# Rearranged norms, added TensorE products and one more returned block in a routed expert layer

**Trace summary.** One profiled execution on the slowest core, in us unless ns is written; L12 is line 12 of the kernel. 1 busy time (PEld: TensorE's weight loads), 2 busy tenths in 40 slices (PEclk: granted clock), 3 DMA queues, 4 the chain that ended last, 5 costly groups with the idle time before them and its releaser, 6 DMA issues.

```text
span 130.5 us, 3493 instructions
## 1 busy us (share of the span) xinstructions
PE 112.7 (86%) x955; PEld 110.4 (85%) x955; DVE 90.1 (69%) x459; ACT 73.9 (57%) x197; POOL 85.6 (66%) x122
## 2 busy tenths in 40 slices
PE   6999998839925999999999999999999999999100
PEld 6989998739914899999999999999999999999000
DVE  0669699899996999299238457645435859894830
ACT  3544539660785964679545665566555455549500
POOL 5973836878787678708787878777787877504510
PEclk9999999999997579999999999999999999999985
DMA  1999999112134352335441534543111391532280
GB/s 20 258 344 387 304 289 255 40 41 66 43 86 91 93 120 63 84 66 138 128 123 40 163 105 134 143 124 111 40 65 40 92 347 52 200 101 85 80 241 0
DMA packets 19281, 16.98 MB, mean 130 GB/s; under 512 B 2320, under 2 KB 16144, under 8 KB 19264
## 3 DMA queue, kind: packets, MB, share of 16 engines
q1 hardware_dynamic: 16272, 11.96, 33.5%
q0 software_dynamic: 2176, 4.42, 9.5%
q10 hardware_dynamic: 816, 0.39, 1.4%
HBM read 10.05 MB, written 6.71 MB: 128 GB/s over the span
## 4 chain that ended last, share of the span: by engine, by line
PE 68%; DVE 14%; POOL 4%; DMA 4%; issue 2%; ACT 2%; POOLq 1%; DVEq 0%; SPq 0%
PE ret_ps L831 26%; PE ret_ps L817 14%; PE u_ps L817 13%; PE ret_ps L708 5%; DVE st L941 3%; PE u_ps L800 2%; DMA xg<-slots_dram 2%; PE ret_ps L743 2%; DMA slots_dram<-rows,slot_of 2%; POOL rstd L532 2%; PE xt_ps L800 2%; POOL slots_dram L549 1%; DVE mv L945 1%; DVE x L955 1%; ACT rows L618 1%
## 5 line engine op out<-in xcount | busy, mean ns | idle before, releaser
L567 POOL DMA_INDIRECT returned_dram<-y,xg x35 | 34.0, 972 | 11.4 <-issue 9.1
L831 PE MATMUL ret_ps<-w,hid_t 128*128 x304 | 40.8, 279 | 0.0
L549 POOL DMA_INDIRECT slots_dram<-rows,slot_of x32 | 31.9, 995 | 13.2 <-issue 8.6
L831 PEld LDWEIGHTS ret_ps<-w,hid_t 128*128 128x128 f32 x304 | 37.8, 196 | 0.0
L817 PE MATMUL u_ps<-xg_t,w_now 128*128 128x128 f32 x160 | 21.7, 280 | 0.5 <-ACT xg_t L653 0.5
L817 PE MATMUL ret_ps<-xg_t,w_now 128*128 128x128 f32 x152 | 21.1, 284 | 0.2 <-ACT xg_t L653 0.2
L817 PEld LDWEIGHTS u_ps<-xg_t,w_now 128*128 128x128 f32 x160 | 20.0, 197 | 0.6 <-issue 0.6
L817 PEld LDWEIGHTS ret_ps<-xg_t,w_now 128*128 128x128 f32 x152 | 19.3, 199 | 0.5 <-issue 0.5
L1282 DVE COPY w_now<-w 128x512 f32 x30 | 13.4, 469 | 6.9 <-issue 5.5
L659 ACT ACTIVATE hid_t<-u_ps 128x512 f32<-128x512 f32 x20 | 11.9, 594 | 10.3 <-PE u_ps L817 10.3
L659 ACT ACTIVATE hid_t<-ret_ps 128x512 f32<-128x512 f32 x19 | 11.3, 595 | 10.3 <-PE ret_ps L817 9.7
(11 more groups left out here) (203 smaller groups left out, 199.7 us busy)
## 6 DMA issues: line engine op xcount, KB each, us to landing
xg<-slots_dram SPq DMA_DIRECT2D x39, 64.5 KB, 2.1
w<-w_dram SPq DMA_DIRECT2D x1, 2048.0 KB, 11.1
yk<-returned_dram SPq DMA_DIRECT2D x3, 512.0 KB, 4.3
x<-x_dram SPq DMA_DIRECT2D x4, 256.0 KB, 5.7
returned_dram<-y,xg POOLq DMA_INDIRECT x35
slots_dram<-pads SPq DMA_DIRECT2D x8, 64.5 KB
slots_dram<-rows,slot_of POOLq DMA_INDIRECT x32, 2.4
yk<-returned_dram SPq DMA_DIRECT2D x2, 256.0 KB, 2.8
```

The lines of the kernel that those rows point to most:

```text
L549: pool.indirect_dma_start(out=slots, out_offset=bass.IndirectOffsetOnAxis(ap=slot_of[:, t, k:k + 1], axis=0), in_=rows[:, t, k, :], in_off ...
L567: pool.indirect_dma_start(out=returned, out_offset=bass.IndirectOffsetOnAxis(ap=xg[i][:, ADDR:ADDR + 1].bitcast(I32), axis=0), in_=y[i][:] ...
L831: mm = pe.matmul(y_of(i), hid_t[i % 2][:, c, :], w2[:, bass.ds(e, 1), c, :].rearrange("p a f -> p (a f)"), start=c == 0, stop=c == FC - 1)
```

**Old kernel.**

| | before |
|---|---|
| median of 3 runs | 132.53 us (131.93 to 132.61) |
| the profiled execution's own time | 132.38 us |
| its span in the profile | 130.5 us |
| TensorE (PE) busy | 112.7 us, 86% |
| VectorE (DVE) | 90.1 us, 69% |
| GpSimd (POOL) | 85.6 us, 66% |
| ScalarE (ACT) | 73.9 us, 57% |
| mean granted TensorE clock | 0.957 of full speed |
| chain that ended last | PE 68%, DVE 14%, POOL 4%, DMA 4% |

**Task.**

```python
def attn(x):                                   # 4 x 512 x 128
    bound = circ_conv(x, bind_key)             # by FFT over the width
    d = sigmoid(decay)
    decay_matrix = where(t >= s, d ** (t - s), 0)
    hologram = einsum('ts,bsd->btd', decay_matrix, bound)
    return x + gate * circ_corr(hologram, unbind_key)

def ffn(x):                                    # 2048 tokens, 8 experts, best 2 of them
    probs = softmax(x @ router_w)
    top_p, top_i = top_k(probs, 2)
    for e in range(8):
        gate_e = sum(where(top_i == e, top_p, 0))
        out += gate_e * (gelu(x @ w1[e]) @ w2[e])    # 128 -> 512 -> 128
    return out

x = x + layernorm(attn(layernorm(x)))
x = x + layernorm(ffn(layernorm(x)))
```

**Modification.** Nothing is changed in what is computed. Seven products on zeros are added to TensorE's program behind the ranks of the third sequence, and the first warming has 11 products in place of 14. On VectorE the scan that makes the decay matrix stands behind the mixing copies, the statistics of the second sequence are interleaved with the choice of the first, the first shift of the third norm moves over from GpSimd, and the join of the third piece stands ahead of the finishing of the first. On GpSimd several negated means and shifts go. The third norm's rows of the last sequence move from steps 6 and 7 of ScalarE's loop to steps 4 and 5 ("fourth norm": that of the fourth sequence), its final norms of tiles 4 to 11 to steps 35 to 38, and the final norm of tiles 12 and 13 is done in two steps, centring and scaling. Three blocks are kept in place of four, so GpSimd sends 36.

```diff
...
 
 KEPT_TILES = (TILES - 2, TILES - 1)
-SENT = BLOCKS - 4
+SENT = BLOCKS - 3
 KEPT = tuple(range(SENT, BLOCKS))
 PIECES = ((0, 4), (4, 8), (8, 12), (12, 14), (14, 16))
...
 LAST_TILE = TILES - 1
 BY_ACT = ((4, 8), (8, 12), (12, 14))
-NORMED_EARLY = (range(4, 7), range(7, 8))
+NORMED_BEFORE = {35: range(4, 5), 36: range(5, 6), 37: range(6, 7)}
+NORMED_BEHIND = {37: range(7, 11), 38: range(11, 12)}
 KEPT_PIECE = len(PIECES) - 1
 assert blocks_before(12) >= FIRSTS[2] + E and SENT >= blocks_before(KEPT_TILES[0]) and KEPT_TILES == tuple(range(*PIECES[-1]))
...
 EVICT_ACT = tuple(range(0, 9)) + tuple(range(30, BLOCKS))
 EVICT_DVE = tuple(range(9, 30))
-SEL_AT = dict(zip((27, 28, 29), KEPT))
+SEL_AT = dict(zip((28, 29), KEPT))
 GATE_ROWS_AT = 26
 FIX_FROM = 12
 EARLY_SEGS = len(EARLY_PHASES) * E
 LATE_SEGS = len(LATE_PHASES) * E
-WARMING = 14
+WARMING = 11
 WARMING_AGAIN = 20
+WARMING_LAST = 7
 RANKED_AFTER = 3
 W1_DEEP = 12
...
 W1_AHEAD = 3
 GROUP = 8
-NORMED_AT = ((2, 0, 0), (2, 1, 1), (3, 0, 6), (3, 1, 7))
+NORMED_AT = ((2, 0, 0), (2, 1, 1), (3, 0, 4), (3, 1, 5))
 EXP_FROM = 15
 LOG2E = 1.4426950408889634
...
                     pool.tensor_scalar(ve[n][:, first:end], mv[n][:, first:end, 1], EPS, 1.0, ALU.add, ALU.mult) \
                         .then_inc(eps_added[n], 1)
-                if n == 2 or (first, end) in BY_ACT:
-                    to = neg_mean[:] if n == 2 else neg_mean3[:, first:end]
-                    pool.tensor_scalar(to, mv[n][:, first:end, 0], -1.0, 0.0, ALU.mult, ALU.add) \
+                if n == 3 and (first, end) == BY_ACT[1]:
+                    pool.tensor_scalar(neg_mean3[:, first:end], mv[n][:, first:end, 0], -1.0, 0.0, ALU.mult, ALU.add) \
                         .then_inc(eps_added[n], 1)
                     asked[n] += 1
...
             one_over_std(0, CHUNKS * (SEQS - 1), TILES)
             one_over_std(2, 0, CHUNKS)
-            pool.wait_ge(rstd_done[2], 1)
-            pool.tensor_tensor(out=shift3[:, 0:CHUNKS], in0=neg_mean[:], in1=rstd[2][:, 0:CHUNKS], op=ALU.mult) \
-                .then_inc(shift3_first, 1)
             one_over_std(1, CHUNKS, 2 * CHUNKS)
             pool.wait_ge(consts, 7)
...
             for first, end in PIECES[2:]:
                 one_over_std(3, first, end)
-                if (first, end) in BY_ACT:
+                if (first, end) == BY_ACT[1]:
                     pool.wait_ge(rstd_done[3], BY_ACT.index((first, end)))
                     pool.tensor_tensor(out=shift4[:, first:end], in0=neg_mean3[:, first:end],
...
             fetch(1)
             gelu(0)
+            fetch(2)
             rows_out(1)
-            fetch(2)
             for i in range(BLOCKS):
                 if i + 2 < BLOCKS:
...
                     if i == at:
                         normed(s, half)
+                normed_back(NORMED_BEFORE.get(i, ()))
                 if i + 1 < BLOCKS:
                     gelu(i + 1)
-                if i == BLOCKS - 2:
-                    normed_back(NORMED_EARLY[0])
-                if i == BLOCKS - 1:
-                    normed_back(NORMED_EARLY[1])
+                normed_back(NORMED_BEHIND.get(i, ()))
                 if i in EVICT_ACT:
                     act.wait_ge(down_mm, i + 1)
...
                     act.activation(x1[:, t, :], x1[:, t, :], ACT.Identity, bias=shift2[:, t:t + 1], scale=1.0) \
                         .then_inc(x1_fixed, 1)
-            normed_back(range(NORMED_EARLY[1].stop, BY_ACT[-1][1]))
+            first, end = BY_ACT[-1]
+            act.wait_ge(aggr_done[3], end)
+            act.activation(neg_mean3[:, first:end], mv[3][:, first:end, 0], ACT.Copy, scale=-1.0).then_inc(negated, 1)
+            act.wait_ge(negated, 1)
+            for t in range(first, end):
+                act.activation(ffn[:, t, :], ff[:, t, :], ACT.Identity, bias=neg_mean3[:, t:t + 1], scale=1.0) \
+                    .then_inc(centred_by_act, 1)
+            act.wait_ge(centred_by_act, end - first)
+            act.wait_ge(rstd_done[3], 2)
+            for t in range(first, end):
+                act.activation(ffn[:, t, :], ffn[:, t, :], ACT.Copy, scale=rstd[3][:, t:t + 1]).then_inc(normed_by_act, 1)
             act.wait_ge(out_done, 1)
             act.dma_start(out_tiles[0], done[:, 0:CHUNKS, :]).then_inc(stored, 16)
...
             up(0)
             ranks(2)
+            warm_up(WARMING_LAST, xt_ps[:, 0, 0:P])
             pe.wait_ge(table_done[0], 2)
             pe.wait_ge(w2_loaded, 16)
...
             at = then(dve.tensor_scalar(dtmp[:, 1:2], dtmp[:, 0:1], 1.0, None, ALU.add))
             passed(at)
-            at = then(dve.reciprocal(decay[:], dtmp[:, 1:2]))
-            passed(at)
-            dve.tensor_tensor_scan(decay_m[:], decay[:].broadcast_to([P, SEQ]), delta[:], 0.0, ALU.mult, ALU.add) \
-                .then_inc(decay_done, 1)
+            decayed = then(dve.reciprocal(decay[:], dtmp[:, 1:2]))
             dve.wait_ge(keys_loaded, 32)
             at = then(dve.tensor_reduce(out=key_sum[:, 0:1], in_=hankel[:, 0, :], axis=AX.X, op=ALU.add))
...
             dve.wait_ge(mixw_mm, 1)
             dve.tensor_copy(wide[:, 0:E], mixw_ps).then_inc(mixw_out, 1)
+            passed(decayed)
+            dve.tensor_tensor_scan(decay_m[:], decay[:].broadcast_to([P, SEQ]), delta[:], 0.0, ALU.mult, ALU.add) \
+                .then_inc(decay_done, 1)
             dve.wait_ge(rstd_done[0], 1)
             for c in range(CHUNKS):
...
             chosen_from = residual(0)
             dve.wait_ge(x1_done, CHUNKS)
-            run(choose(0, chosen_from), spread(2, 0))
+            run(choose(0, chosen_from), in_turn(spread(2, 0), spread(1, 1)))
             less_top(0)
-            run(spread(1, 1))
+            dve.wait_ge(rstd_done[2], 1)
+            dve.scalar_tensor_tensor(out=shift3[:, 0:CHUNKS], in0=mv[2][:, 0:CHUNKS, 0], scalar=-1.0,
+                                     in1=rstd[2][:, 0:CHUNKS], op0=ALU.mult, op1=ALU.mult).then_inc(shift3_first, 1)
             run(find_slots(0))
             run(exponents(0))
...
                     dve.tensor_scalar(ffn[:, t, :], sel_banks[t], mv[3][:, t, 0:1], None, ALU.subtract) \
                         .then_inc(ff_normed, 1)
-                dve.wait_ge(normed_by_act, 8)
-                add_input(2)
                 dve.wait_ge(normed_by_act, 10)
                 add_input(3)
...
             put_together(1)
             early_one_over_std()
+            put_together(2)
             finish(0)
-            put_together(2)
             dve.wait_ge(normed_by_act, 4)
             add_input(1)
             put_together(3)
+            dve.wait_ge(normed_by_act, 8)
+            add_input(2)
             for t in KEPT_TILES:
                 kept_together(t)
             finish_kept()

...
```

More of the change, by code:

```diff
@@ L159, in build @@
         rstd = [sb(f"rstd{n}", [P, TILES]) for n in range(4)]
-        neg_mean = sb("neg_mean", [P, CHUNKS])
         neg_mean3 = sb("neg_mean3", [P, TILES])
@@ L358, in build @@
         normed_by_act = sem("normed_by_act")
+        negated = sem("negated")
+        centred_by_act = sem("centred_by_act")
         ff_done = sem("ff_done")
```

**Predicted.** Bound from 42 to 117 us by the second block's start, the blocks' rate and the tail; 0.4 + 0.85 + 1.5 + 1.4 = 4.1 us gained, giving 128.4 us, range 126.7 to 130.8.

**Outcome.** The kernel now needs 1.3% less time.

The changed kernel takes 131.03 us (median of 15 runs, 129.74 to 135.38) against 132.61 us before: a ratio of 0.9873, 95% interval 0.9841 to 0.9905, so some 1.7 us less. The ratio leaves out runs over 1.5% above the fastest of their kernel (five of the 15 after, none before), the median is over all. The profiled execution took 130.33 us, with a span of 128.6 us.

What follows compares the result with a forecast made beforehand.

Steps and rivals of the forecast that it cites:

- the front: Everything up to the last block: scan 0.4 us, second sequence 0.85 us and clock 1.5 us, forecast at 2.75 us together.
- the tail's term: Behind the last block: joining the third piece sooner fills VectorE's 1.68 us idle, despite one more send; 1.4 us gain.
- The scan ahead of the key sums: VectorE's head: moving a 1.22 us scan to where VectorE waited gains 0.4 us, as inputs may land late.
- The second sequence: GpSimd sheds two negations and a shift before the releasing norm, statistics interleaved with choosing: all dispatches 0.85 us earlier.
- The clock: TensorE's pause at 42 us: warming avoids slow products costing some 2.6 us; 1.5 us counted after possible losses.
- ScalarE's crowded steps: Steps 4 and 5: the added fourth norm crowds ScalarE and may wait for its shift, reducing the clock's gain.
- The fourth norm's place: In steps 4 and 5 it removes GpSimd's 3.26 us wait, so its backlog of returns won't hold the earlier end back.

**Why the prediction was right in direction and wrong in size.**

The forecast was faster, by 4.1 us to 128.4 us, with a range up to 130.8 us. The kernel became faster, by 1.7 us (ratio 0.9873), and 131.03 us lies above the range.

The forecast had 2.75 us for the front (all that the change does up to the last block: scan, second sequence, clock) and 1.4 us for the tail behind it. With the front alone and the old tail the kernel gains 1.35 us (ratio 0.9898); the tail adds 0.25%, 0.3 us. So about 1.4 us of what is missing lies in the front and 1.1 us in the tail, and had either been as forecast, the time would lie within the range.

**The main cause: one more send at the end.** Keeping three blocks in place of four put a 36th indirect DMA between the last blocks and the end. With four blocks kept and all else as changed the kernel took 129.17 us, ratio 0.9766, so this part alone costs 1.07%, 1.4 us. In the changed kernel's chain the send starts at 113.45 us and lands 3.46 us later, the load of the last piece takes another 2.67 us, and TensorE waits 0.93 us for it. Keeping four blocks is worth much the same with the fourth sequence's norm in its old steps (0.9855 to 0.9758), and 0.7% without the warming (0.9943 to 0.9870), though in these two pairs the intervals overlap. The step that failed is the tail's term: I wrote that one block less is multiplied but that the last transfer waits for one more send, and counted 1.4 us of gain for the tail as a whole. I let the new order of the joins and the later transfer stand as one number. Measured, they are two of about the same size with opposite signs: the new order gains 1.3% (0.9898 with the old tail, 0.9766 with the new order and four kept), the send gives back 1.07%, and 0.25% is left, 0.3 us.

The multiplication that is saved by not keeping a fourth block was never worth that: in the trace it is four instructions that begin 0.22 us apart in pairs, 0.45 us in all.

**The mechanism of the send.** A kept block needs a product behind its eviction. A sent one needs an eviction, an indirect DMA, its landing, a load and its landing, one behind the other, and all of it starts with one of the last blocks. The traces here have 2.25 us from the start of the last send to its landing with four kept, and 3.46 us with three, GpSimd's own instruction of just under 1 us included; why the later one takes longer they don't show. The Trainium skill, DMA: Bandwidth & Descriptors, section "Latency and other measured facts", puts the fixed cost of a DMA at about 2 us, smaller where the memory is lightly loaded.

**The scan ahead of the key sums** was counted at 0.4 us, and this step failed: it gained next to nothing. I feared that the inputs might land late, and they did: the keys land at 6.05 us, when the old order had just ended its scan. In the seven traces with the scan moved the key sum starts between 6.03 and 6.55 us, against 6.12 us before, so the move was worth 0.09 us at most. A wait that stands behind other work doesn't show in a trace until that work is moved. I took it half into account, where the engine's next input had to be looked up.

**The second sequence** was counted at 0.85 us, and here too the step failed. VectorE does start its residual 0.70 us earlier (23.03 against 23.73 us). But the first dispatch starts at 23.75 against 24.03 us, 0.28 us earlier: GpSimd now waits 0.76 us for ScalarE's rows, and ScalarE has not become faster (the operation waited for starts at 23.27 us; before, at 23.21). Most of the gain moved into a new wait on an engine that the change did not help there. The 0.28 us reach the second block, which starts at 42.65 against 42.93 us.

**The clock** was counted at 1.5 us, 2.6 less what ScalarE's crowded steps would take back. That was about right. From the second block's start to the fourth's the changed kernel needs 3.86 us in place of 6.11, 2.25 us less; ScalarE then waits 0.94 us for the shift in step 4, and with the 0.28 us of earlier start 1.58 us arrive at the last block. Without the warming, four blocks kept, the kernel took 130.43 us against 129.17 us: 1.0%, 1.4 us, with intervals that overlap a little. In the trace of that kernel without the warming the last up products start 0.47 us earlier than before and 1.11 us later than in the changed kernel. So most of what the front gains is the warming's: 1.11 us of 1.58 by the traces, and by the ratios 1.4 us, about all of the front's 1.35 us. The granted clock is 0.50, the 1.2 GHz level, behind the 1.60 us pause of the kernel before, and 1.00 throughout 42 to 44 us where the pause is filled. The Trainium skill, TensorE: Matmul & The Clock Gate, section "HAM oscillation — how this bites in real kernels", tells of waits for DMA that leave the next group of products to start at the lower clock; the traces agree in kind, 2.05 us against 1.13 us for eight products, though the waits here (1.83 and 1.60 us, with a block's first products between them) are shorter than those of its example.

**The fourth norm's place** was taken to help GpSimd, whose 3.26 us wait for those rows went. But most of it would have gone anyway: back in steps 6 and 7, with four blocks kept, the wait is 1.21 us, as ScalarE reaches these steps earlier. Nor is its place in steps 4 and 5 a loss that could have been avoided. Back in steps 6 and 7 the kernel took 129.14 us, no different from 129.17 us: TensorE's gap at 54 us goes, and a wait of 1.33 us for the rows of a later block comes in its place.

The sum from ratios: 1.35 us for the front, 1.75 us for the new order of the tail, 1.4 us given back by the send, 1.7 us in all. It is bound to add up, since each step is the difference of two kernels in a row; how well each is known is told by its interval, 0.3 to 0.7% to either side. Within the front the split between dispatch and clock is read from the traces and was not measured apart, and the scan's move was not tried alone.

**What to carry to other kernels.**

Price a transfer that a change adds behind the last work as a chain of its own (eviction, send, landing, load, landing), and compare it with the compute that it saves: here saving 0.45 us of products cost 1.4 us. Before counting the removal of work ahead of an operation, look up when that operation's next input arrives, and the next engine's: 0.70 us on VectorE became 0.28 us at the dispatch, where ScalarE's rows came no earlier. A short pause of TensorE can be dearer than its length: behind 1.6 us of it 2.25 us went into slow products, and filling it with products on zeros paid.

**What the runs showed of the hardware.**

The landing of one and the same kind of send, 128 rows of 512 bytes each, varied: the last send on the chain took 2.23 and 2.25 us in two traces with four blocks kept, and 3.35, 3.46 and 5.38 us in the three with three kept. The longest was in one execution of the kernel with the norm in steps 6 and 7 and three kept blocks (134.02 us, median 130.99 us); its chain holds the line

```profile
113.98 5.38 DMA returned_dram<-y,xg
```

There TensorE waited 3.03 us for the last piece, and the last products then ran at a granted clock of 0.50: pairs of instructions followed each other every 0.43 us, in place of 0.22 us in the changed kernel.

```profile
122.14 0.80 PE L871 MATMUL xt_ps<-yk,delta 128*128 128x128 f32 x2 [3.03 <-DMA yk<-returned_dram]
```

The runs of the kernels with three kept blocks reach 135 us (30 runs), those with four kept and the new tail end at 130.95 us (12 runs). A late landing of the last send would explain it, but only one of the long executions was traced, so that is not shown.

Warming doesn't always come in time. In an execution of the kernel with the old tail (132.49 us, median 131.03 us) the clock had fallen before the pause; the warming products themselves took 3.33 us in place of 1.81 and held the second block up:

```profile
39.23 2.05 PE L815 MATMUL u_ps<-xg_t,w_now 128*128 128x128 f32 x8 [0.46 <-ACT xg_t L651]
...
41.33 3.33 PE L706 MATMUL xt_ps<-warm_src 128*128 128x128 f32 x14
...
45.33 1.24 PE L815 MATMUL ret_ps<-xg_t,w_now 128*128 128x128 f32 x8 [0.24 <-DVE x L951]
```

There TensorE had waited 2.64 us for rows at 38.44 us, where in the changed kernel that wait was 0.85 us. The length of that wait alone doesn't tell: with four kept it was 2.20 us and the clock stayed at 1.00, and with three kept and no warming it was 1.94 us and the clock was 0.50 from 39 us on. Up to there the two kernels have the same program on TensorE.

The head of the kernel isn't equally long in every execution. In two of the eight traces an operation of VectorE on the keys, started at 6.55 us, ended at 6.84 us, and the first dispatch started at 23.28 and 23.30 us. In the changed kernel's it took 0.83 us and the dispatch started at 23.75 us. What holds the operation up is open; such 0.45 us stand between single traces and have to be taken out before two of them are compared.

```profile
6.56 0.83 DVE L938 TENSOR_SCALAR h0c<-hankel,key_sum 128x128 f32<-128x128 f32 x1
6.55 0.29 DVE L938 TENSOR_SCALAR h0c<-hankel,key_sum 128x128 f32<-128x128 f32 x1
```

The first line is the changed kernel's, the second that of the kernel with four kept.
